# Axis stages: products written in place over `cbuf` and `rbuf` in three chunk slots, 14 of 24 blocks summed by accumulating transfers, 37 of 96 products on GpSimd

### Which function is being tuned?

```python
c = jnp.flip(jnp.cumsum(jnp.flip(shifted(dA), 1), 1), 1)      # sums of dA behind each step
c = jnp.exp(jnp.minimum(c, 15.0))
x = jnp.cumsum(dB_u * c, axis=1) / (c + 1e-06)                # [b, l, 192, 96]
y = jnp.einsum('bldn,bln->bld', x, C) + u * D
...
h_out = bn_eval(...mamba(columns)...); w_out = bn_eval(...mamba(rows)...)
return h_out + w_out + x
```

### Which lines change?

- `xr`, `wr` and `sent` are gone. `cbuf` and `rbuf` have three slots instead of two. VectorE writes its products over c in `cbuf`, and the weighted products over the ratio in `rbuf`, but for those that begin `sm` and `held`. GpSimd's adds and the accumulating transfers read `rbuf`.
- A chunk's slot of `cbuf` is filled again when TensorE has summed the chunk three back. A slot of `rbuf` is filled again when the adds and the transfers of the chunk three back are done: ScalarE now waits for them where VectorE waited before.
- 14 blocks instead of 11 begin in `held` or go there by transfer (8 and 6 of the groups' 12 each), so 20 units instead of 26 stay with GpSimd's adds or begin `sm`. The places of the transfers are listed in `SEND_AT`; each send first waits for the transfer before it.
- Products 9, 41 and 89, wide ones of VectorE (L1189) before, move to GpSimd.

```diff
--- before.py
+++ after.py
@@ -846,13 +846,10 @@
         pieces = sb("pieces", [128, 3, JB * TB], BF16)
         bct = sb("bct", [128, 2, 2 * 2 * NX])
         lt = sb("lt", [128, 2, 2 * JQ, TB], BF16)
-        cbuf = sb("cbuf", [128, 2, 16, DX])
-        rbuf = sb("rbuf", [128, 2, 16, DX])
-        xr = sb("xr", [128, 3, 2 * DX])
-        wr = sb("wr", [128, 3, 4, DX])
+        cbuf = sb("cbuf", [128, 3, 16, DX])
+        rbuf = sb("rbuf", [128, 3, 16, DX])
         sm = sb("sm", [128, 2, 4, DX])
         held = sb("held", [128, 2, 8, DX])
-        sent = sb("sent", [128, 2, 8, DX])
         tb = sb("tb", [128, 6, 2, TB])
         yb = sb("yb", [128, JB, 2, 64])
         yz = th[:].rearrange("p (j t) -> p j t", j=JB)
@@ -906,25 +903,22 @@
         XS_CH, SX_CH, DT_CH, LOG_CH, BC_CH, P1_CH, P2_CH, O_CH, SZ_CH = 0, 1, 3, 3, 5, 5, 6, 8, 9
         STEPS_U, SUFFIX_U, REST_U, PIECE_U, RESID_U = 17, 20, 25, 28, 37
         XC_P, PREFIX_P, GATED_P, GATE_P = 17, 38, 57, 82
+        EXTRA = [9, 41, 89]
         LESS, PLAIN, MORE = [35], [33], [3, 2, 82]
-        OTHER = [P for P in range(4, PAIRS) if P % 8 in (3, 5, 7) and P not in LESS]
-        WIDE = [P for P in range(PAIRS) if P % 8 == 1 and P not in PLAIN] + MORE
+        OTHER = [P for P in range(4, PAIRS) if P % 8 in (3, 5, 7) and P not in LESS or P in EXTRA]
+        WIDE = [P for P in range(PAIRS) if P % 8 == 1 and P not in PLAIN + EXTRA] + MORE
         SCALED = sorted(OTHER + WIDE)
         NS2, RING = len(SCALED), 6
         THIRD, LEAD = (1, 2), 8
         OWN = PAIRS - len(OTHER)
 
-        SENT = ((0, 2, 4, 6, 8, 10), (0, 2, 4, 6, 8))
+        SENT = ((0, 2, 3, 5, 6, 8, 9, 11), (0, 2, 3, 5, 6, 8))
         KEPT = [[u for u in range(UN) if u // 2 not in SENT[g]] for g in range(2)]
-        FOLD_AT = ((1, 3), (1, 22))
+        SEND_AT = {6: (0, 2), 9: (0, 3), 14: (0, 5), 16: (0, 6), 19: (0, 8), 22: (0, 9), 25: (0, 11), 29: (0, None),
+                   31: (1, 2), 34: (1, 3), 37: (1, 5), 40: (1, 6), 43: (1, 8), 46: (1, None)}
         HELD_AT, TREE_AT = (33, 49), (36, 50)
         RINGED = [(g, u) for g in range(2) for u in KEPT[g][1:]]
-        CARRIER = {}
-        for g in range(2):
-            for b in SENT[g][1:]:
-                CARRIER[min((h, u) for h, u in RINGED if h * UN + u > g * UN + 2 * b + 1)] = (g, b)
-            CARRIER[FOLD_AT[g]] = (g, None)
-        SENDS = [CARRIER[at] for at in sorted(CARRIER)]
+        SENDS = [SEND_AT[at] for at in sorted(SEND_AT)]
         BLOCKS = [x for x in SENDS if x[1] is not None]
         SUMS = []
         for U in range(3 * UN):
@@ -940,6 +934,15 @@
         def summed(what, g, n):
 
             return SUMS.index((what, g, n)) + 1
+
+        def kept_until(ch):
+
+            return summed("add", *[x for x in RINGED if x[0] * UN + x[1] < 4 * ch + 4][-1])
+
+        def sent_until(ch):
+
+            mine = [x for x in BLOCKS if (x[0] * UN + 2 * x[1]) // 4 == ch]
+            return 16 * SENDS.index(mine[-1]) + 16 if mine else None
 
         def ahead(what, g, n):
 
@@ -1185,15 +1188,15 @@
                         dve.wait_ge(s_fe, bc_done)
                     if P % 8 == 0:
                         dve.wait_ge(s_c, T * GRP + 3 * ch + 3)
+                    c2 = cbuf[:, ch % 3, n % 16:n % 16 + 2, :]
                     if P in WIDE:
-                        v.tensor_tensor(xr[:, P % 3, :].rearrange("p (m d) -> p m d", m=2),
-                                        cbuf[:, ch % 2, n % 16:n % 16 + 2, :],
+                        v.tensor_tensor(c2, c2,
                                         pdx[:, g * DX:(g + 1) * DX].unsqueeze(1).broadcast_to([128, 2, DX]),
                                         ALU.mult).then_inc(s_x, 1)
                         return
                     for m in range(2):
                         ins = v.scalar_tensor_tensor(
-                            xr[:, P % 3, m * DX:(m + 1) * DX], cbuf[:, ch % 2, (n + m) % 16, :],
+                            c2[:, m, :], c2[:, m, :],
                             bct[:, par, g * 2 * NX + n + m:g * 2 * NX + n + m + 1], pdx[:, g * DX:(g + 1) * DX],
                             ALU.mult, ALU.mult)
                     ins.then_inc(s_x, 1)
@@ -1206,33 +1209,20 @@
 
                 def place(g, u, at):
 
-                    if u in KEPT[g]:
-                        return sm[:, g, at, :] if u == KEPT[g][0] else wr[:, RINGED.index((g, u)) % 3, at, :]
-                    k, at = SENT[g].index(u // 2), u % 2 * 4 + at
-                    return held[:, g, at, :] if k == 0 else sent[:, BLOCKS.index((g, u // 2)) % 2, at, :]
+                    if u == KEPT[g][0]:
+                        return sm[:, g, at, :]
+                    if u // 2 == SENT[g][0]:
+                        return held[:, g, u % 2 * 4 + at, :]
+                    return rbuf[:, (g * UN + u) // 4 % 3, u % 4 * 4 + at, :]
 
                 def room(T, g, u):
 
-                    first = isinstance(T, int) and T == 0
-                    if u in KEPT[g]:
-                        n = RINGED.index((g, u)) if u != KEPT[g][0] else None
-                        if n is not None and n >= 3:
-                            dve.wait_ge(s_add, T * NA + NA + summed("add", *RINGED[n - 3]))
-                        elif not first and n is not None:
-                            before = max(m for m in range(len(RINGED)) if m % 3 == n % 3)
-                            dve.wait_ge(s_add, T * NA + summed("add", *RINGED[before]))
-                        elif not first:
-                            dve.wait_ge(s_add, T * NA + summed("tree", g, 0))
-                    elif u % 2 == 0 and u // 2 == SENT[g][0]:
-                        if not first:
-                            dve.wait_ge(s_add, T * NA + summed("held", g, 0))
-                    elif u % 2 == 0:
-                        n = BLOCKS.index((g, u // 2))
-                        if n >= 2:
-                            dve.wait_ge(s_da, T * 16 * ND + (SENDS.index(BLOCKS[n - 2]) + 1) * 16)
-                        elif not first:
-                            before = [x for m, x in enumerate(BLOCKS) if m % 2 == n % 2][-1]
-                            dve.wait_ge(s_da, T * 16 * ND - ND * 16 + (SENDS.index(before) + 1) * 16)
+                    if isinstance(T, int) and T == 0:
+                        return
+                    if u == KEPT[g][0]:
+                        dve.wait_ge(s_add, T * NA + summed("tree", g, 0))
+                    elif u == 2 * SENT[g][0]:
+                        dve.wait_ge(s_add, T * NA + summed("held", g, 0))
 
                 def weighted(T, par, P):
 
@@ -1247,7 +1237,7 @@
                         ins = v.scalar_tensor_tensor(
                             place(g, u, (P % 2) * 2 + m), pz[:, P % 2, m * DX:(m + 1) * DX],
                             bct[:, par, g * 2 * NX + NX + n + m:g * 2 * NX + NX + n + m + 1],
-                            rbuf[:, ch % 2, (n + m) % 16, :], ALU.mult, ALU.mult)
+                            rbuf[:, ch % 3, (n + m) % 16, :], ALU.mult, ALU.mult)
                     ins.then_inc(s_wd, 1)
 
                 a_pieces()
@@ -1368,9 +1358,9 @@
                 def c_group(T, ch, j, free):
                     G = 3 * ch + j
                     if free:
-                        act.wait_ge(s_z, T * PAIRS + 8 * ch - 8)
+                        act.wait_ge(s_z, T * PAIRS + 8 * ch - 16)
                     act.wait_ge(s_e, T * GRP + 2 * GRP + G + 1)
-                    a.activation(cbuf[:, ch % 2, :, 64 * j:64 * j + 64].rearrange("p n (b d) -> p b n d", b=2),
+                    a.activation(cbuf[:, ch % 3, :, 64 * j:64 * j + 64].rearrange("p n (b d) -> p b n d", b=2),
                                  pe_e[:, G % 2 * 2:G % 2 * 2 + 2, :].rearrange("p b (n d) -> p b n d", d=32),
                                  ACT.Sigmoid, bias=C_BIAS).then_inc(s_c, 1)
 
@@ -1392,8 +1382,15 @@
                 def r_group(T, ch, j, free):
                     G = 3 * ch + j
                     if free:
-                        act.wait_ge(s_wd, T * PAIRS + 8 * ch - 6)
-                    a.activation(rbuf[:, ch % 2, :, 64 * j:64 * j + 64].rearrange("p n (b d) -> p b n d", b=2),
+                        if ch < 3:
+                            act.wait_ge(s_add, T * NA + kept_until(ch + 9))
+                            if sent_until(ch + 9):
+                                act.wait_ge(s_da, T * 16 * ND - 16 * ND + sent_until(ch + 9))
+                        else:
+                            act.wait_ge(s_add, T * NA + NA + kept_until(ch - 3))
+                            if sent_until(ch - 3):
+                                act.wait_ge(s_da, T * 16 * ND + sent_until(ch - 3))
+                    a.activation(rbuf[:, ch % 3, :, 64 * j:64 * j + 64].rearrange("p n (b d) -> p b n d", b=2),
                                  pe_e[:, G % 2 * 2:G % 2 * 2 + 2, :].rearrange("p b (n d) -> p b n d", d=32),
                                  ACT.Sigmoid, bias=R_BIAS, scale=-1.0).then_inc(s_r, 1)
 
```

(30 more changed lines are left out.)

### Where does the old version spend its time?

How to read it: one execution, slowest core, us unless ns; L and a number is a source line. 1 busy time by engine, 2 the same in 40 slices (tenths; PEclk the granted TensorE clock), 3 DMA queues, 4 the chain that set the end, 5 groups by cost and what they waited for, 6 DMA issues and landing times. The chain is left out here.

```text
span 17344.5 us, 317054 instructions
## 1 busy us (share of the span) xinstructions
PE 15345.0 (88%) x72568; PEld 9862.9 (57%) x72568; DVE 15921.2 (92%) x42443; ACT 15021.8 (87%) x26177; POOL 14270.5 (82%) x11720
## 2 busy tenths in 40 slices
PE   8888999999999999999799999998998999997788
PEld 3335666666666666666566666666666666663233
DVE  7999999999999999999899999999999999996799
ACT  7768999999998999999799999999989999894588
POOL 4668888888888888888788888888888888886677
PEclk9999999999999999999899999999999999998899
DMA  2004444444444444444344444444444444443000
GB/s 42 16 18 73 83 83 82 84 83 81 82 83 82 83 83 84 83 80 82 67 84 83 83 84 83 82 81 83 83 81 86 82 81 82 83 82 58 20 15 14
DMA packets 1146585, 1251.52 MB, mean 72 GB/s; under 512 B 919521, under 2 KB 938621, under 8 KB 1144701
## 3 DMA queue, kind: packets, MB, share of 16 engines
q0 software_dynamic: 202752, 1006.72, 30.5%
q1 hardware_dynamic: 938596, 221.43, 10.4%
q10 hardware_dynamic: 3352, 2.14, 0.1%
HBM read 152.05 MB, written 71.35 MB: 13 GB/s over the span
## 5 line engine op out<-in xcount | busy, mean ns | idle before, releaser
L1509 POOL TENSOR_TENSOR h_sm<-h_sm,h_wr 128x768 f32<-128x768 f32 x1536 | 3004.8, 1956 | 201.4 <-DMA h_held<-h_sent 96.9
L1509 POOL TENSOR_TENSOR w_sm<-w_sm,w_wr 128x768 f32<-128x768 f32 x1536 | 2992.2, 1948 | 152.9 <-DVE w_wr L1247 86.1
L1709 PE MATMUL w_pz<-w_xr,w_tri 128*128 128x384 f32 x6144 | 2725.1, 526 | 385.0 <-DVE w_sent L1247 166.5
L1709 PE MATMUL h_pz<-h_xr,h_tri 128*128 128x384 f32 x6144 | 2710.9, 523 | 369.2 <-DVE h_sent L1247 166.6
L1531 POOL TENSOR_TENSOR w_cbuf<-w_cbuf,w_dxs 128x384 f32<-128x384 f32 x2176 | 2369.0, 1124 | 763.2 <-ACT w_cbuf L1373 739.3
L1531 POOL TENSOR_TENSOR h_cbuf<-h_cbuf,h_dxs 128x384 f32<-128x384 f32 x2176 | 2367.0, 1126 | 725.4 <-ACT h_cbuf L1373 700.3
L1373 ACT ACTIVATE w_cbuf<-w_pe_e 128x1024 f32<-128x1024 f32 x2304 | 2366.2, 1027 | 604.5 <-PE w_pz L1705 366.7
L1373 ACT ACTIVATE h_cbuf<-h_pe_e 128x1024 f32<-128x1024 f32 x2304 | 2370.2, 1029 | 548.4 <-PE h_pz L1705 314.5
L1396 ACT ACTIVATE w_rbuf<-w_pe_e 128x1024 f32<-128x1024 f32 x2304 | 2372.6, 1030 | 65.4 <-DVE w_wr L1247 57.1
L1396 ACT ACTIVATE h_rbuf<-h_pe_e 128x1024 f32<-128x1024 f32 x2304 | 2373.3, 1030 | 53.1 <-DVE h_wr L1247 45.7
L1247 DVE SCALAR_TENSOR_TENSOR w_wr<-w_pz,w_bct,w_rbuf 128x192 f32<-128x192 f32 x6144 | 2208.1, 411 | 152.9 <-POOL w_sm L1509 93.3
(11 more groups left out here) (383 smaller groups left out, 30646.8 us busy)
## 6 DMA issues: line engine op xcount, KB each, us to landing
h_held<-h_sent POOLq DMA_DIRECT2D x576, 768.0 KB, 5.8
w_held<-w_sent POOLq DMA_DIRECT2D x576, 768.0 KB, 5.9
h_lt<-pieces_s SPq DMA_DIRECT2D x512, 96.0 KB, 7.1
h_held<-h_held POOLq DMA_DIRECT2D x128, 384.0 KB, 4.0
w_lt<-pieces_s SPq DMA_DIRECT2D x512, 96.0 KB, 7.8
w_held<-w_held POOLq DMA_DIRECT2D x128, 384.0 KB, 4.0
pieces_s<-h_pieces SPq DMA_DIRECT2D x384, 48.0 KB, 2.1
pieces_s<-w_pieces SPq DMA_DIRECT2D x384, 48.0 KB, 2.1
```

Of the source, the lines that this page charges most:

```text
L1509: tt(sm[:, g], sm[:, g], wr[:, RINGED.index((g, u)) % 3], ALU.add).then_inc(s_add, 1)
L1709: t.matmul(pz[:, P % 2, 0:2 * DX], tri[:], x, start=True, stop=True).then_inc(s_z, 1)
```

### How fast was the old version?

| what | before |
|---|---|
| time, median of 3 runs | 17346.53 us (17337.49 to 17361.01) |
| span of the profiled execution | 17344.5 us |
| VectorE busy over the span | 15921.2 us (92%) |
| TensorE busy | 15345.0 us (88%) |
| ScalarE busy | 15021.8 us (87%) |
| GpSimd busy | 14270.5 us (82%) |
| DMA queue of GpSimd (software) | 1006.72 MB, 30.5% of 16 engines |

### What was predicted before the run?

VectorE was taken to bound the axis phases, TensorE and ScalarE close behind. Per tile 14 us lost less 4 given back, less overlap, made +8 us, times 128 about +1050 us: 18400 us, range 17250 to 19400.

### Faster or slower?

The kernel now needs 23.8% more time.

The changed kernel takes 21479.13 us (median of 4 runs, 21472.65 to 21485.8), the kernel before 17348.86 us (median of 4 runs too): a ratio of 1.2379, with a 95% interval from 1.2363 to 1.2396. That is 4130 us more, or 32 us in each of the 128 tiles.

The account below looks back on a forecast made before the run.

Parts of the forecast that it names:

- pair, add, landing of 5.8 us and ratio group: At TensorE's fill of chunk 5: pair 29, add, landing and group take 8.8 us against some 4.4; over 4 us lost.
- chunks 4, 5, 7 and 10: Ratio slots awaiting landings: chunk 5 loses over 4 us, chunk 10 about 5, chunks 7 and 4 about 2 and 1.
- the sum of the losses in a tile: Per tile: 14 us lost, 4 given back, +10; less some overlap with idle time, +8 us.
- what is given back: Lighter VectorE and GpSimd, with VectorE's and ScalarE's waits for old buffers gone, give back about 4 us per tile.
- what overlaps: Part of the added waiting falls in idle time already there, taking +10 us in a tile to +8.
- perhaps another 2 us: On GpSimd, products 41, 83 and 89 wait for newest c ahead of sends the next chunk needs: perhaps 2 us.
- The expected gain: If TensorE never stands at the fill, lighter VectorE and GpSimd win 2 us per tile: 17090 us; chance of faster 0.2.

### Why the direction was right and the size was wrong

**What the time is.** The main cause is the release of the ratio's slots. A chunk is 8 pairs of states, and ScalarE writes its ratio in three instructions (ratio groups) into one of three slots. The changed kernel lets ScalarE write a chunk's ratio only when the transfers that read the chunk three back have landed, and it picks blocks and places for these transfers so that they land late. ScalarE waited 4609 us for them over the two phases, 36 us in a tile, against a loss of 4130 us, 32 us in a tile. TensorE's third group of exponents of the chunk needs that ratio group, the sums of the next pairs stand behind it, and VectorE works on those sums: in 2000 us of the first phase ScalarE waited 491 us for transfers, TensorE 408 us for ScalarE, and VectorE 336 us for TensorE's sums ahead of its products over the ratio. Giving the ratio a fourth slot and c two instead of three, with all transfers, products and sums as they were, took the kernel from 21479 to 18569 us. Keeping the three slots and taking back the choice and the places of the blocks (11 transfers instead of 14, with the second block of each chunk left to adds) took it to 17755 us.

**The mechanism, right.** The prediction said that pair, add, landing of 5.8 us and ratio group take 8.8 us where TensorE comes by after 4.4 us, and named chunks 4, 5, 7 and 10 as the places. The landing is 5.8 us in the median in the changed kernel too, and all four chunks show the wait.

**The size, wrong.** The term that failed is the sum of the losses in a tile. It said 14 us lost, and +8 us after what is given back and what overlaps; a tile became 32 us longer. From 3000 to 5000 us, 13.8 tiles of the changed kernel, ScalarE's waits for transfers by chunk were in the mean 4.7 us at chunk 4, 2.4 at 5, 3.2 at 6, 5.3 at 7, 2.8 at 8, 11.7 at 10, 1.9 at 11 and 3.3 at chunk 0: 35.4 us in a tile. The four places that the prediction had named made 24 us of this where it had put 12, with chunk 5 too high (4) and chunks 4, 7 and 10 too low (1, 2 and 5). The other four made 11 us where it had "perhaps another 2 us" for all that the order of GpSimd's queue does. It was worked out chunk by chunk, each from the pair before it, as though the earlier chunks were in time. That is not all of it: chunk 4 lost 4.7 us and not 1 although the three chunks before it hardly waited (0.05 us in the mean). What the lighter engines gave back was not measured apart.

**What was missed: a delay is passed on.** Three links make a ring. Only one transfer is in flight, since each sums into the same `held`, so a late one delays the next. GpSimd waits for that landing ahead of its products, so it stands still meanwhile. And a product of the newest chunk needs c, which ScalarE makes behind the very ratio group that waits for the transfer; the next send stands behind that product. In one stall at chunk 10 all three show. Its first send left at 3600.37 us and landed 9.4 us later. GpSimd, after an add, a product and two adds, stood idle 2.4 us until then, so the second send left at 3610.87. The ratio group began 5.7 us after it, with 11.5 us of waiting behind it. And the third send left only at 3622.11, behind a product for which GpSimd had been idle 6.7 us until ScalarE's c. The landing of that first block is a part of the miss too: in 3000 to 5000 us it took 7.5 to 9.7 us each of its 14 times, 8.9 in the mean, where the prediction had 5.8 for every transfer. From 3598 to 3612 us one hardware queue, with four transfers of SyncE's, took 51.8% of the 16 DMA engines' time; whether that slowed the block was not tried.

Two experiments, of one run each, price the queue. With every send ahead of its unit's products and add, and nothing else changed but a 1-element operation, the kernel took 19125 us, 2354 us less. With the three moved products back on VectorE it took 20772 us, 707 us less. These gains and those of the fourth slot and of the old blocks overlap: together they are more than the loss. That a delay is passed on is read from the stall and from these two runs; what each link is worth in the 35 us of a tile was not measured apart.

The Trainium skill, "DMA: Bandwidth & Descriptors", section "Anatomy of one DMA — SWDGE (gpsimd) path", says that the DMA engines don't wait on semaphores and that any such wait is on the issuing engine's sequencer. The trace agrees in where the wait stands: GpSimd was idle ahead of its products until an accumulating transfer had landed, 59.8 us of 2000 for blocks.

**The clock, not in the prediction.** From 3000 to 5000 us TensorE was granted 0.89 of its full clock where it had 0.99. The granted clock round the stall at chunk 10 of the changed kernel (stretch, busy PE, PEld, DVE, ACT, POOL, clock, DMA share, GB/s):

```profile
3598.00:3606.00 8.00, 7.50 (x36) 4.54 (x35) 8.00 (x26) 7.11 (x14) 6.58 (x6) 1.00 1.30 151
3606.00:3618.00 12.00, 1.23 (x4) 0.48 (x5) 1.94 (x6) 1.40 (x2) 5.93 (x6) 0.72 0.47 93
3618.00:3621.50 3.50, 3.50 (x12) 2.66 (x11) 1.55 (x5) 3.48 (x6) 0.34 (x1) 0.51 0.00 0
3621.50:3626.00 4.50, 4.50 (x30) 3.69 (x28) 4.48 (x14) 4.22 (x11) 4.50 (x5) 1.00 0.61 120
```

Four products of a pair in the last stretch (start, duration); the four at 3618.08 in the stretch ahead of it took 1.51 us:

```profile
3623.43 0.82 PE L1708 MATMUL h_pz<-h_cbuf,h_tb 128*128 128x192 f32 x4
```

After 10.7 us with nothing to do TensorE was granted 0.51, the 1.2 GHz level, in the stretch behind the stall (3618 to 3621.5 us): four products of a pair took 1.51 us there, and 0.82 at the full 2.4 GHz. So a stall costs a little more than its own length. TensorE's 1025 us of added busy time, with an unchanged number of instructions, fit this; they were not added up stall by stall, and how much of them is on the path was not measured apart. The Trainium skill, "TensorE: Matmul & The Clock Gate", Part 1, describes a clock gate with a state at half rate and one at full rate; the trace agrees with the two levels.

**The expected gain.** Less work for VectorE and GpSimd was there, as forecast (VectorE 15861 us busy instead of 15921, GpSimd 13634 instead of 14270), but neither engine sets the end any more once TensorE stands at the fill. Even with the old blocks the kernel in place was not faster: 17755 us with three slots of each and 17820 us with four of the ratio, against 17349. With four slots and the old blocks, ScalarE did not wait for a transfer in the 2000 us looked at, VectorE's work in place took 410 ns where it had taken 411, GpSimd was busy 14629 us instead of 14270, and TensorE waited 4.7 us in a tile for products of GpSimd, a wait that the kernel before does not show. What of this last 410 to 470 us is due to the three more products on GpSimd, and what to its waiting for transfers ahead of them, stays open.

### What carries over to other kernels?

When a result is written in place, its slot is free only when the last reader is done, and if that reader is a transfer, its landing, its place in the issuing queue and the wait for the transfer before it all count as time that the slot is held. Write that time beside the time until the slot is needed, for each slot, and follow it round once: if the send stands behind work that needs what the freed slot allows, a delay feeds itself and the sum of the separate delays is too small. Before changing buffers, try sending earlier in the queue (2354 of 4130 us here) or picking the blocks that are finished first (3724 us).

### What did the runs show of the hardware?

- After a stall of 10.7 us TensorE's granted clock was 0.51 in the next stretch (3618 to 3621.5 us), and its products took nearly twice as long (1.51 us for four, 0.82 us at clock 1.00).
- Accumulating transfers of 768 KB landed 5.8 us after issue in the median with 12 as with 9 of them in a tile. Single transfers took up to 11.8 us in the changed kernel, and up to 9.9 in the kernel before. One block, the first behind the fold of group 0, took 7.5 to 9.7 us each of its 14 times in 3000 to 5000 us.
- VectorE's three-operand product cost the same in place (409 to 410 ns) as into a buffer of its own (411 ns).
